# Norm centring and quantiser sizes on ScalarE, residual bias on GpSimd, and a norm's scale carried in block scales

**Profile.** The page is one execution under the profiler, slowest core; times in us unless marked ns, Lnnn a source line. Parts: engine busy times, 40 slices in busy tenths (PEclk is TensorE's granted clock), DMA queues, the critical chain, the costliest instruction groups (busy, mean ns, idle before and its releaser), DMA issues.

```text
span 2245.0 us, 40465 instructions
## 1 busy us (share of the span) xinstructions
PE 2085.6 (93%) x14292; PEld 1958.7 (87%) x14292; DVE 1862.9 (83%) x5043; ACT 1103.8 (49%) x2114; POOL 1415.0 (63%) x1429
## 2 busy tenths in 40 slices
PE   3799998999989999899988999899998999989997
PEld 3689997999888998799988999789998899978997
DVE  7887789887898778987799877988779887898776
ACT  1445454544555545555554554455454554554542
POOL 4476557765577656765567655676556765577556
PEclk7899999999999999999999999999999999999998
DMA  2000000000000000000000000000000000000000
GB/s 76 10 18 18 8 20 17 20 18 8 18 20 18 20 15 11 17 20 18 18 20 8 18 19 15 19 20 9 17 18 19 18 20 8 18 17 20 8 8 15
DMA packets 39178, 39.37 MB, mean 18 GB/s; under 512 B 3521, under 2 KB 38722, under 8 KB 38978
## 3 DMA queue, kind: packets, MB, share of 16 engines
q1 hardware_dynamic: 38978, 36.78, 5.3%
HBM read 19.99 MB, written 16.78 MB: 16 GB/s over the span
## 4 chain that ended last, share of the span: by engine, by line
PE 55%; DVE 26%; POOL 11%; issue 4%; ACT 3%; DMA 0%; SPq 0%; POOLq 0%; DVEq 0%; ACTq 0%
PE psS L935 9%; PE psS L937 9%; PE psS L936 9%; PE psO L935 7%; PE psO L937 6%; PE psO L936 6%; DVE xp L759 3%; POOL hq L427 3%; DVE hamax L741 2%; DVE ffn L737 2%; DVE x L914 2%; PE psA L1070 2%; POOL ffn L462 2%; DVE chunk_max L800 2%; POOL ffn L421 2%
## 5 line engine op out<-in xcount | busy, mean ns | idle before, releaser
L564 ACT ACTIVATE probs<-psS,exp_bias 128x128 f32<-128x128 f32 (+15 forms) x128 | 149.7, 1170 | 579.8 <-DVE exp_bias L812 579.8
L935 PE MATMUL psS<-wgu_hi,xT_hi 128*128 128x352 f32 x1024 | 346.4, 338 | 25.5 <-DVE xT_lo L833 24.5
L935 PE MATMUL psO<-v_hi,pT_hi 128*128 128x256 f32 x1088 | 332.1, 305 | 16.8 <-DVE pT_lo L723 16.7
L936 PE MATMUL psS<-wgu_lo,xT_hi 128*128 128x352 f32 x1024 | 333.2, 325 | 0.0
L937 PE MATMUL psS<-wgu_hi,xT_lo 128*128 128x352 f32 x1024 | 332.9, 325 | 0.0
L937 PE MATMUL psO<-v_hi,pT_lo 128*128 128x256 f32 x1088 | 311.3, 286 | 0.0
L936 PE MATMUL psO<-v_lo,pT_hi 128*128 128x256 f32 x1088 | 310.5, 285 | 0.0
L458 POOL TENSOR_TENSOR rstd<-ve,minus_half 128x1 f32<-128x1 f32 x128 | 94.6, 739 | 268.9 <-DVE ve L848 268.9
L421 POOL TENSOR_TENSOR xv<-x,xinv 128x256 f32<-128x256 f32 x128 | 79.7, 622 | 278.5 <-DVE xinv L754 278.5
L935 PE MATMUL psS<-yT_hi,qT_hi 128*128 128x512 f32 (+3 forms) x640 | 242.8, 379 | 1.6 <-DVE wd_lo L709 1.5
L935 PEld LDWEIGHTS psO<-v_hi,pT_hi 128*128 128x128 f32 x1088 | 210.1, 193 | 28.0 <-DVE pT_lo L723 24.8
(11 more groups left out here) (155 smaller groups left out, 6416.3 us busy)
## 6 DMA issues: line engine op xcount, KB each, us to landing
y_in<-in_L_attn_y_all SPq DMA_DIRECT2D x32, 512.0 KB, 3.9
out<-x SPq DMA_DIRECT2D x128, 128.0 KB, 1.7
raw_d<-in_L_ffn_w_down SPq DMA_DIRECT2D x1, 704.0 KB, 7.4
ffn<-in_L_ffn_w_gate SPq DMA_DIRECT2D x1, 640.0 KB, 5.1
ffn<-in_L_ffn_w_up SPq DMA_DIRECT2D x1, 640.0 KB, 6.2
probs<-in_L_attn_Wq SPq DMA_DIRECT2D x1, 256.0 KB
probs<-in_L_attn_Wk SPq DMA_DIRECT2D x1, 256.0 KB
probs<-in_L_attn_Wv SPq DMA_DIRECT2D x1, 256.0 KB
```

Source lines behind the costliest of these rows:

```text
L564: act.activation(probs[:, t % 2, 0:(i + 1) * P], psS[:, 0:(i + 1) * P], ACT.Exp, bias=exp_bias[:, t % 2:t % 2 + 1], accum_out=row_sum[:, t ...
L935: pe.matmul(dst, a_hi, b_hi, start=first, stop=False)
L936: pe.matmul(dst, a_hi, b_lo, start=False, stop=False)
```

**Timings so far.**

| what | value |
|---|---|
| time, median of 3 runs (lowest to highest) | 2248.44 us (2247.0 to 2250.52) |
| profiled execution: its own time, its span | 2246.83 us, 2245.0 us |
| mean granted TensorE clock | 0.977 |
| TensorE (PE) busy | 2085.6 us, 93% of the span |
| VectorE (DVE) busy | 1862.9 us, 83% |
| GpSimd (POOL) busy | 1415.0 us, 63% |
| ScalarE (ACT) busy | 1103.8 us, 49% |
| chain of work that ended last | PE 55%, DVE 26%, POOL 11%, issue 4%, ACT 3% |
| ScalarE's copy of a 128x256 tile (xT_hi), mean | 0.38 us |

**Computes.**

```python
def fp4_quant_dequant(x):                      # blocks of 16 along the last dim
    xb = x.reshape(shape[:-1] + (shape[-1] // 16, 16))
    scale = jnp.maximum(jnp.max(jnp.abs(xb), axis=-1, keepdims=True) / 6.0, 1e-12)
    idx = jnp.searchsorted(_MID, jnp.abs(xb / scale))     # grid 0 .5 1 1.5 2 3 4 6
    return (_GRID[idx] * jnp.sign(xb / scale) * scale).reshape(shape)

def fp4_linear(x, w):
    return jnp.einsum('bsk,nk->bsn', fp4_quant_dequant(x), fp4_quant_dequant(w))

q = (x @ Wq + bq) / 16.0; k = x @ Wk + bk; v = x @ Wv + bv
w = softmax(causal(q @ k.T))                                # per sequence
x = layernorm(x + (w @ v) @ Wo + bo)                        # eps 1e-5, no gain or bias
h = silu(fp4_linear(x, w_gate)) * fp4_linear(x, w_up)       # 256 -> 704
x = layernorm(x + fp4_linear(h, w_down))                    # 704 -> 256
```

**Change tried.** VectorE's passes z1 -> x1 (subtract the mean, multiply by 1/std) and z2 -> x2 go to ScalarE as Identity with a bias: ScalarE writes nx1 = mean - z1, without the factor 1/std, and c2 and x2 for the second norm in two passes, one step apart (LAG becomes 6). The block maxima of the first quantiser are taken on nx1; 1/std enters xscale as a factor per row, and with the sign -1 turns nx1 round again; the residual of the second norm multiplies nx1 by the stored 1/std and subtracts the down product from it (nz2 is minus z2). The two powers per step on GpSimd become one with two columns. The bit mask that took the exponent on VectorE is replaced by ScalarE's Abs with a factor 2^22, written as fp32r, and VectorE's magic becomes a single maximum with 1.5 times 2^22. hscale takes the place of hdiv, so one of the three small operations on the block scales of h is gone. The residual add yb = y_in + vbias moves from VectorE to GpSimd. Left out of the diff: the declarations of semaphores, the counts that follow from them, and wscale of the down weights, which is divided by NUDGE.

```diff
@@ -42,12 +42,13 @@
-LAG = 5
+LAG = 6
...
+SPREAD = 2.0 ** 22
...
@@ -102,15 +103,16 @@
-        z1, x1 = sb("z1", [P, H]), sb("x1", [P, 4, H])
-        xv, xp = sb("xv", [P, H]), sb("xp", [P, H])
+        z1, nx1 = sb("z1", [P, H]), sb("nx1", [P, 4, H])
+        xv, xp = sb("xv", [P, H]), sb("xp", [P, H], F32R)
...
-        gate, h, hv, hp = (ffn[:, n, :] for n in range(4))
+        gate, h, hv = (ffn[:, n, :] for n in range(3))
+        hp = ffn[:, 3, :].bitcast(F32R)
...
-        z2, x2 = sb("z2", [P, H]), sb("x2", [P, 2, H])
+        nz2, c2, x2 = sb("nz2", [P, H]), sb("c2", [P, 2, H]), sb("x2", [P, 2, H])
...
@@ -118,10 +120,12 @@
-        st1, mv1, ve1, rstd1 = sb("st1", [P, 6]), sb("mv1", [P, 2]), sb("ve1", [P, 1]), sb("rstd1", [P, 1])
-        st2, mv2, ve2, rstd2 = sb("st2", [P, 6]), sb("mv2", [P, 2]), sb("ve2", [P, 1]), sb("rstd2", [P, 1])
-        xamax, xdiv, xinv = (sb(n, [P, H // BLOCK]) for n in ("xamax", "xdiv", "xinv"))
-        hamax, hdiv, hinv = (sb(n, [P, INNER // BLOCK]) for n in ("hamax", "hdiv", "hinv"))
+        st1, st2 = sb("st1", [P, 6]), sb("st2", [P, 6])
+        moments = sb("moments", [P, 2, 2])
+        mv1, mv2 = moments[:, 0, :], moments[:, 1, :]
+        ve, rstd = sb("ve", [P, 2]), sb("rstd", [P, 8, 2])
+        xamax, xsize, xinv = (sb(n, [P, H // BLOCK]) for n in ("xamax", "xsize", "xinv"))
+        hamax, hinv = (sb(n, [P, INNER // BLOCK]) for n in ("hamax", "hinv"))
...
@@ -277,6 +282,14 @@
+        def rstd1(tile):
+            return rstd[:, (tile + 1) % 8, 0:1]
+        def rstd2(tile):
+            return rstd[:, (tile + 5) % 8, 1:2]
...
@@ -415,9 +429,16 @@
             shift_product(0, 0)
-            def quant_div(done, it, t, out, src, inv, n, scale, each):
-                wait(pool, scale, after_tile(it, t, each, each))
+            def residual(it, t):
+                if t % CHUNK == CHUNK - 1:
+                    wait(pool, turned_y, after_pair(it, 2 * (t // CHUNK) + 1))
+                wait(pool, ln1, after_tile(it, t - 2, 4, 2))
+                pool.tensor_tensor(yb[:, t % 2, :], y_in[:, t % (2 * CHUNK), :], vbias[:, :], ALU.add).then_inc(yb_set, 1)
+            def quant_div(done, it, t, out, src, inv, n, scale, each, at):
+                wait(pool, scale, after_tile(it, t, each, at))
                 pool.tensor_tensor(blocks(out), blocks(src), spread(inv, n), ALU.mult).then_inc(done, 1)
...
@@ -438,57 +459,54 @@
                     wait(pool, x_magic, after_tile(it, t - 2, more=1))
-                    pool.tensor_tensor(xv[:, :], xv[:, :], xp[:, :], ALU.add).then_inc(x_quant, 1)
+                    pool.tensor_tensor(xv[:, :], xv[:, :], xp[:, :].bitcast(F32), ALU.add).then_inc(x_quant, 1)
                     wait(pool, x_quant, after_tile(it, t - 2, 4, 2))
-                    pool.tensor_tensor(xp[:, :], xv[:, :], xp[:, :], ALU.subtract).then_inc(x_quant, 1)
+                    pool.tensor_tensor(xp[:, :].bitcast(F32), xv[:, :], xp[:, :].bitcast(F32), ALU.subtract).then_inc(x_quant, 1)
                     wait(pool, x_quant, after_tile(it, t - 2, 4, 3))
+                    wait(pool, x_scale, after_tile(it, t - 2, 4, 4))
                     wait(pool, turned_x, after_tile(it, t - 3, more=1))
-                    pool.tensor_tensor(blocks(xq[:, :]), blocks(xp[:, :]), spread(xscale[:, t % 2, :], H // BLOCK),
+                    pool.tensor_tensor(blocks(xq[:, :]), blocks(xp[:, :].bitcast(F32)), spread(xscale[:, t % 2, :], H // BLOCK),
                                        ALU.mult).then_inc(x_quant, 1)
...
                 if has(3):
-                    quant_div(h_quant, it, t - 3, hv, h, hinv[:, :], INNER // BLOCK, h_scale, 5)
+                    quant_div(h_quant, it, t - 3, hv, h, hinv[:, :], INNER // BLOCK, h_scale, 4, 4)
+                if has(0):
+                    residual(it, t)
                 if has(-1):
                     shift_product(it, t + 1)
-                if has(5):
-                    wait(pool, ln2, after_tile(it, t - 5, 4, 4))
-                    pool.tensor_tensor(rstd2[:, :], ve2[:, :], minus_half[:, :], ALU.pow).then_inc(rstd2_set, 1)
                 def h_add():
...
                         wait(pool, h_magic, after_tile(it, t - 3, more=1))
-                        pool.tensor_tensor(hv, hv, hp, ALU.add).then_inc(h_quant, 1)
+                        pool.tensor_tensor(hv, hv, hp.bitcast(F32), ALU.add).then_inc(h_quant, 1)
                 def h_subtract():
...
                         wait(pool, h_quant, after_tile(it, t - 3, 4, 2))
-                        pool.tensor_tensor(hp, hv, hp, ALU.subtract).then_inc(h_quant, 1)
+                        pool.tensor_tensor(hp.bitcast(F32), hv, hp.bitcast(F32), ALU.subtract).then_inc(h_quant, 1)
                 def h_product():
...
                         h_times_scale(it, t - 3)
-                def first_rstd():
-                    if has(1):
-                        wait(pool, ln1, after_tile(it, t - 1, 5, 5))
-                        pool.tensor_tensor(rstd1[:, :], ve1[:, :], minus_half[:, :], ALU.pow).then_inc(rstd1_set, 1)
+                def rstds():
+                    if has(1) or has(5):
+                        wait(pool, var_set, t)
+                        pool.tensor_tensor(rstd[:, t % 8, :], ve[:, :], minus_half[:, :], ALU.pow).then_inc(rstd_set, 1)
                 def x_div():
                     if has(1):
-                        quant_div(x_quant, it, t - 1, xv[:, :], x1[:, (t - 1) % 4, :], xinv[:, :], H // BLOCK,
-                                  x_scale, 4)
+                        quant_div(x_quant, it, t - 1, xv[:, :], nx1[:, (t - 1) % 4, :], xinv[:, :], H // BLOCK,
+                                  x_scale, 4, 3)
                 if short(t):
-                    parts = first_rstd, h_add, x_div, h_subtract
+                    parts = rstds, h_add, x_div, h_subtract
                 elif short(t - 1):
-                    parts = h_add, first_rstd, h_subtract, x_div, h_product
+                    parts = h_add, rstds, h_subtract, x_div, h_product
                 else:
-                    parts = h_add, h_subtract, h_product, first_rstd, x_div
+                    parts = h_add, h_subtract, h_product, rstds, x_div
                 for part in parts:
...
@@ -552,11 +570,26 @@
                                    ACT.Silu).then_inc(silu_done, 1)
+                def size_of(quant, tile, dst, src, done):
+                    wait(act, quant, after_tile(it, tile, 4, 1))
+                    act.activation(dst, src, ACT.Abs, scale=SPREAD).then_inc(done, 1)
+                if has(2):
+                    size_of(x_quant, t - 2, xp[:, :].bitcast(F32), xv[:, :], x_abs)
                 copy_p(0)
+                if has(6):
+                    wait(act, rstd_set, t - 1)
+                    wait(act, c2_set, after_tile(it, t - 6, more=1))
+                    wait(act, stored[t % 2], 16 * ((t - 6) // 2 + 1))
+                    act.activation(x2[:, t % 2, :], c2[:, t % 2, :], ACT.Identity, scale=rstd2(t - 6)).then_inc(x2_done, 1)
                 copy_p(1)
...
                     copy_work(it, *work[0])
+                if has(3):
+                    size_of(h_quant, t - 3, hp.bitcast(F32), hv, h_abs)
                 if has(0):
...
@@ -568,6 +601,10 @@
                 copy_p(3)
+                if has(5):
+                    wait(act, ln2, after_tile(it, t - 5, 3, 3))
+                    act.activation(c2[:, (t - 5) % 2, :], nz2[:, :], ACT.Identity, scale=-1.0, bias=mv2[:, 0:1]).then_inc(c2_set, 1)
                 if has(0):
...
@@ -584,12 +621,17 @@
                     copy_work(it, *work[3])
+                if has(1):
+                    wait(act, ln1, after_tile(it, t - 1, 4, 4))
+                    act.activation(nx1[:, (t - 1) % 4, :], z1[:, :], ACT.Identity, scale=-1.0,
+                                   bias=mv1[:, 0:1]).then_inc(nx1_set, 1)
                 if has(2):
...
                 if has(2) and has(-1):
-                    act.activation(table_probe[:, :], minus_half[:, :], ACT.Exp)
+                    act.activation(table_probe[:, :], minus_half[:, 0:1], ACT.Exp)
             for t in range(BATCH * TILES + LAG):
...
@@ -742,27 +785,10 @@
-                def block_scale(done, tile, each, amax, scale, div, inv):
-                    wait(dve, done, after_tile(it, tile, each, each - 3))
-                    dve.tensor_scalar(scale, amax, SIXTH, 1e-12, ALU.mult, ALU.max).then_inc(done, 1)
-                def block_div(done, tile, each, amax, scale, div, inv):
-                    dve.tensor_scalar(div, amax, SIXTH * NUDGE, 1e-12 * NUDGE, ALU.mult, ALU.max).then_inc(done, 1)
-                def block_inv(done, tile, each, amax, scale, div, inv):
-                    wait(dve, done, after_tile(it, tile, each, each - 1))
-                    dve.reciprocal(inv, div).then_inc(done, 1)
-                def exponents(done, quant, tile, v, magic):
-                    wait(dve, quant, after_tile(it, tile, 4, 1))
```

(143 more changed lines are left out.)

**Effect.** The edit cost 3.3% of the run time.

The kernel became slower: 2322.65 us, median of 4 runs (2320.7 to 2323.39), beside 2248.35 us for the kernel before, median of 4 runs too; ratio 1.0328, 95% interval 1.031 to 1.0346. The profiled execution has a span of 2319.9 us. VectorE lost 310 us of busy time, ScalarE gained 286 us, and GpSimd stayed within 8 us of where it was.

A forecast was written before the change was run, and what follows sets the result against it. Early steps bound by a VectorE-GpSimd ring, late ones by TensorE; 2.6 us in some three steps, then 1.5 and 0.5, gives 70 to 95 over eight batches, late gaps about 10, drain costing 1 to 2: 2158 us, 8 in 10 between 2115 and 2210.

The forecast's parts named there:

- The prediction's sum: One early step: minus 1.78 minus 1.57, plus about 0.4 plus 0.3 us, taking 15.52 us to 12.9.
- the ring: Early in each batch: a loop through VectorE and GpSimd, from one GpSimd product into hq to the next, every 15.52 us.
- the centring: First norm's centring, moved from VectorE to ScalarE: estimated to come back there as about 0.4 us.
- hops between engines: Early steps: handovers between engines after work moves to ScalarE, charged about 0.3 us.
- the late steps: Late in a batch, where TensorE sets the pace: only small gaps gained, about 10 us in all.
- the extra step at the end: One more drain step after the last tile, claimed to cost 1 to 2 us.
- The strongest rival: ScalarE, issuing in order, waits for xv before copying probabilities: 0.3 us in each of 128 steps, 2285 us; slower 0.06.
- the centring and scaling of the first norm: VectorE in early steps: removing this pass takes 1.78 us out of the ring.
- the exponent pass over xv: VectorE in early steps: removing this pass takes 1.57 us out of the ring.
- GpSimd's price: GpSimd gains the residual add, 0.74 us, and loses one of two powers, so it stays near 10.97 us.

**Why the prediction was wrong.**

**The main cause.** The change put the Abs over h into ScalarE's list ahead of the exponential, and with it a wait for GpSimd's quotient hv. ScalarE works its list in order, so the exponential, v_hi and xT_hi of every early step stood behind that wait: the exponential started at 931.48 us though its bias had been ready since 928.24. VectorE's low half of v waited 4.61 us for v_hi, the moments of the first norm stand behind it in VectorE's list, GpSimd's power waits for those moments (5.05 us, 1.97 before), and GpSimd's list from that power on leads to the next hv, so it is a ring. Adding that wait alone, with no work, to the kernel before brought 2322.1 us, beside 2322.7 for the changed kernel; moving the one instruction behind the xT_hi copy in five steps of sixteen took 2322.7 to 2260.0 us. That the first two times agree so closely is in part chance, since the changed kernel has a second loss and a gain that about balance.

**The step that failed.** The prediction's sum charged the ring about 0.7 us for the work that goes to ScalarE: 0.4 for the centring and 0.3 for hops between engines, as long as ScalarE is short of work. The two Abs passes (0.42 and 0.79 us each in the changed kernel), the wait for hv that one of them brings and the place of both in ScalarE's list had no term in it. Measured in an early step, the part of the ring from the end of hv to GpSimd's power for the first norm grew from 3.46 to 6.42 us. The part from there to the next hv shrank by 1.05 us, and 15.54 us became 17.45, where the prediction had 12.9.

**The second cause.** The centring of the first norm went ahead of the first silu on ScalarE, and waited there for the moments (138 us in all); VectorE's wait for silu grew from 2.7 to 202 us in all. Moved between the two silus it gave back 29.8 us by itself, and both moves together 96.8 us, to 2225.8 us, 1% under the kernel before. Even then the first part of the ring, from the end of hv to GpSimd's power, takes 4.91 us and not 3.46. In the trace ScalarE's copy qT_hi still stands behind the Abs of h, and VectorE waits 2.14 us for it ahead of z1. That this is the rest of the cost is read from the trace and not shown, as no run moved the Abs further.

**Where the time is set.** That the early steps of each batch are a ring through VectorE and GpSimd and that the late ones are TensorE's was right for the kernel before. Nearly all of the difference lies in five of sixteen steps, 9.2 us a batch, and the stretch of late steps holds TensorE for 59.74 us of 60. But the change put a stretch of ScalarE's list into the ring (the Abs of h, the exponential, v_hi), and there the prediction did not follow it. Two small terms were off too: the late steps were to give about 10 us, and the eleven steps behind the first five gave 0.2 us a batch, and the extra step at the end was to cost 1 to 2 us and cost 4.9.

**The strongest rival, taken too lightly.** The prediction named ScalarE's order as the way to a slower end, but looked at the other new wait, the one for xv ahead of the first copy of the probabilities, and gave slower 0.06. In the changed kernel that wait sums to 67 us, that for hv to 398 us. That ScalarE is busy for 7.45 us of 15.52 was taken as room. In the kernel before ScalarE was already idle 5.7 and 5.3 us ahead of the exponential in two such steps; what the exponential needs there is not ScalarE's time but its promptness once the bias is ready.

**The size of the gain.** The prediction took 1.78 us (the centring and scaling of the first norm) and 1.57 us (the exponent pass over xv) of VectorE off the ring, 2.6 us net. It said itself that these two carry time in which VectorE stands beside a busy GpSimd, and counted them in full all the same. VectorE and GpSimd in the kernel before:

```profile
890.88 0.40 DVE L909 TENSOR_SCALAR x<-z,mv,rstd 128x256 f32<-128x256 f32 x1
891.20 1.80 DVE L914 TENSOR_SCALAR x<-z,mv,rstd 128x256 f32<-128x256 f32 x1
...
895.48 1.67 DVE L759 TENSOR_SCALAR xp<-xv 128x256 uint32<-128x256 uint32 x1
```

```profile
891.10 1.75 POOL L462 TENSOR_TENSOR ffn<-ffn 128x704 f32<-128x704 f32 x1
```

The same operation on the second norm takes 0.40 us; on the first norm it starts 0.10 us after GpSimd's add and ends with it, at 893.00 beside 892.85. The exponent pass ran from 895.48 to 897.15 beside GpSimd's subtract from 895.30 to 897.00, which GpSimd had to finish in any case. GpSimd waited for VectorE only 0.56 us behind that subtract and 1.87 us at xv, and after the change 0.32 and 1.13. Those differences come to 0.98 us, and the part of the ring that runs on GpSimd fell by 1.05 us. With the exponent pass alone left out of the kernel before, the time fell by 10.2 us, where 1.57 us in 40 steps would be 63; the wait passed to a scaling of 44 elements a partition, which went from 0.17 to 1.44 us. That step of the prediction read a stretched duration as work.

**GpSimd's price.** The new residual add of 0.74 us on GpSimd was not the cost: with it back on VectorE the changed kernel took 2332.7 us, 10 us more. GpSimd stayed near its load as forecast, 10.79 us of an early step beside 10.97.

The Trainium skill, page "SBUF — State Buffer", section "Who interferes with whom", says that VectorE and GpSimd share a pair of ports as an exclusive lock, that tensor_scalar in its two-port forms takes it and that the side that comes second blocks for the whole instruction. This case's traces agree: VectorE's scaling of 44 elements takes 0.19 us in the median step and up to 1.35 us in the changed kernel, and in the early step that was read it ends at 925.52 us, beside 925.48 for GpSimd's subtract.

**What to carry to other kernels.**

Before a piece of work is moved to an engine with idle time, look at what the moved instruction waits for and what stands behind it in that engine's list: a wait for a late producer belongs behind every instruction that others are waiting for. Add the wait alone to the old kernel, without the work; that tells the cost of the order from the cost of the load in one run. And when a removed operation lasts far longer than the same operation elsewhere, its duration is itself mostly a wait, which the next operation can inherit. Then the gain is at most the wait of the engine that it releases, and can be well below it: of 0.56 and 1.87 us of waiting on GpSimd, 2.43 us together, the change took away 0.98 us, and the exponent pass alone took 0.24 us of the 0.56.

**What the runs showed of the hardware.**

Whether VectorE's operation is stretched beside GpSimd depended on its kind. In the changed kernel, in the early step, with GpSimd's subtract running from 923.78 to 925.48:

```profile
923.63 0.52 DVE L784 TENSOR_REDUCE hamax<-ffn 128x22 f32<-128x352 f32 x1
924.19 1.33 DVE L805 TENSOR_SCALAR hscale<-hamax 128x44 f32<-128x44 f32 x1
925.43 0.28 DVE L791 TENSOR_SCALAR xp<-xp 128x256 fp32r<-128x256 f32 x1
```

The block maximum runs beside it at its usual 0.52 us; the scaling of 44 elements a partition lasts to its end. With an add of two SBUF tensors on VectorE either side can be the one that is held up. In the kernel before, the add of the residual bias started 0.12 us after GpSimd's hq in one step and took 1.55 us, while hq took 1.39:

```profile
899.86 1.55 DVE L820 TENSOR_TENSOR yb<-y_in,vbias 128x256 f32<-128x256 f32 x1
```

In another step it started 0.15 us ahead of hq and took 0.47 us, while hq took 1.57. With the add back on VectorE in the changed kernel and its start 0.02 us behind that of hq, hq took 1.68 us and the add 0.41.

The mean granted TensorE clock was lower in the two early steps of the changed kernel that were read, 0.80 and 0.91, than in two of the kernel before, 0.89 and 1.00. Over the whole execution it was 0.961 in the changed kernel and 0.969 in the kernel before with the wait added, whose times differ by less than 1 us. What share of the loss the lower clock has in the early steps was not separated.
